# Embedding an image from chunks of 32 channels on four sets of rows, and a bias table whose inner layer is a matmul

## The diff under test

The image lies in eight chunks of 32 channels. In each, partition 32p + c holds channel c's rows that are p modulo 4, so that 128 partitions are 32 channels on four sets of rows, and a contraction of the embed is over 32 channels and the four row offsets. Each chunk has statistics of its own (8 `bn_stats`, one aggregate) and a group chain of its own, with a group matrix that also adds over the four sets. The first 12 statistics of 64 stand ahead of the embed, the others are spread over the planes. The weights are loaded in a matching order.

The table's inner layer is one matmul with 8 contraction rows per 128 hidden units and 504 positions: the weights and positions as high and low parts, the positions laid out on a grid of 8 rows made by 8 sums on 8 partitions. ScalarE and VectorE share 16 ReLUs of 128x1008 that read PSUM. The heads' matmuls write four column groups of 32 output partitions, and the table is stored in two pieces.

All row blocks of the DCT sums are now loaded (32 instead of 25 loads of 512 KB), and GpSimd takes them in quarter steps between weights during the embed. The first two loads of bias are issued after 20 planes instead of after all 32; a window copy stands behind them.

```diff
+CHUNKS = 8
+RELU_ON_VECTOR = (1, 4, 7, 10, 13)
-STATS_AFTER = [2] + [3] * 10
-STATS_DONE_AT = len(STATS_AFTER) - 1
+STATS_AHEAD = 4
+STATS_AFTER = [4, 2, 2, 2, 2, 3, 3, 2] + [2] * 16
+CHAIN_AT = {1: 1, 5: 2, 8: 3, 12: 4, 16: 5, 20: 6, 24: 7}
...
         def embed_plane(e):
-            k, qp = divmod(e, 2)
-            i, nh = divmod(k, 2)
-            return i // 4, i % 4, 2 * qp, nh
+            return e // 4, 2 * (e % 2), e // 2 % 2
...
+            def load_chunk(j, pieces=1):
+                rows = HP // pieces
+                for i in range(pieces):
+                    name = f"x_in{j}" if pieces == 1 else f"x_piece{i}"
+                    for p in range(PT):
+                        sp.dma_start(chunks[32 * p:32 * p + 32, j, W * rows * i:W * rows * (i + 1)].rearrange("c (h w) -> c h w", w=W),
+                                     x[32 * j:32 * j + 32, PT * rows * i + p:PT * rows * (i + 1) - PT + p + 1:PT, :]).then_inc(s[name], 16)
...
-            for k in range(8):
-                load_x(k, 4 if k == 7 else 1)
-                if k == 7:
-                    sp.dma_start(consts[:, :], a["consts"]).then_inc(s["const_in"], 16)
...
+            sp.dma_start(consts[:, 0:256], a["consts"][:, 0:256]).then_inc(s["const_in"], 16)
+            load_chunk(0, 2)
+            load_embed_w(0)
+            load_embed_w(1)
...
+            for i in range(6):
+                load_embed_w(W_SLOTS + 2 * i)
+                load_embed_w(W_SLOTS + 2 * i + 1)
...
+                if i < 4:
+                    load_chunk(4 + i)
+                for h in windows_after.get(i, ()):
+                    load_window(h)
...
-            sp.wait_ge(s["xl_done"], plane_parts(SUBS - 1))
+            sp.wait_ge(s["c_done"], 20)
             load_bias(sp, 0)
+            load_bias(sp, 1)
+            load_window(7)
...
+            def relu(n):
+                act.wait_ge(s["pre_mm"], n + 1)
+                if n >= 6:
+                    act.wait_ge(s["tab_mm"], n // 2 - 2)
+                to, src = relu_operands(n)
+                nc.scalar.activation(to, src, ACT.Relu).then_inc(s["relu_act"], 1)
...
+            relu(1)
+            relu(4)
+            x_stats(0)
+            x_stats(1)
+            for i, n in enumerate(RELU_ON_VECTOR[2:]):
+                relu(n)
+                x_stats(2 * i + 2)
+                x_stats(2 * i + 3)
             x_dev(0)
             x_veps(0)
...
+            def table_hidden(n):
...
+                for b in range(2):
...
+                    ins = nc.tensor.matmul(PS[n % 3][:, 512 * b:512 * b + GRID], w1_turned[:, 128 * kt:128 * kt + 128], rel_grid[:, cb, :],
+                                           start=True, stop=True)
...
+            def table_heads(step):
...
+                for i in range(4):
+                    ins = nc.tensor.matmul(PB[g][32 * i:32 * i + 32, 0:GRID], heads, hid[step % 3][:, i, :],
                                            start=kt == 0, stop=kt == KT - 1)
...
+            table_heads(TAB_PAIRS // 2 - 1)
+            pe.wait_ge(s["group_done"], 2)
+            x_group_mean(0)
+            x_group_var(0)
```

More of the change, by code:

```diff
@@ L30 @@
 KT = CPB // 128
+KT_IN = 3 + 8
 REL = 2 * HP - 1
@@ L177, in build @@
         rstd1 = vec[:, 56:58]
+        mvx = vec_x[:, 0:2 * CHUNKS].rearrange("p (j t) -> p j t", t=2)
+        devx, varx, vepsx, rstdx, negmx, meanx = (vec_x[:, (2 + i) * CHUNKS:(3 + i) * CHUNKS] for i in range(6))
         mean, gneg, centre = vec[:, 60:62], vec[:, 62:64], vec[:, 64:66]
@@ L234, in in_rows, with group_ps, relu_done, grid_ready @@
             return part.rearrange("p (h w) -> p h w", w=WP_)
[L236 to L240, removed]
+        def group_ps(j, what):
+            if j == 0:
+                return PS[1][:, 512 * what:512 * what + 1]
+            at = [e for e in CHAIN_AT if CHAIN_AT[e] == j][0]
+            return centred_ps[at % 2][:, what, 0:1]
         def weights_after(e):
-            moved = {4: 7}
-            return [w for w in range(2, 16) if moved.get(w, 4 * (w // 2 - 1) + 2 + w % 2) == e]
+            return [w for w in range(2, 16) if 4 * (w // 2 - 1) + 2 + w % 2 == e]
         def plane_parts(e):
             return e + 2
[L251 to L258, removed]
+        def relu_done(n):
+            if n in RELU_ON_VECTOR:
+                return s["relu_dve"], RELU_ON_VECTOR.index(n) + 1
+            return s["relu_act"], n + 1 - sum(m < n for m in RELU_ON_VECTOR)
+        def grid_ready(cb):
+            return (s["grid_dve"], cb + 1) if cb < 2 else (s["grid_pool"], cb - 1)
+        def relu_operands(n):
+            step, half = divmod(n, 2)
+            return (hid[step % 3][:, 2 * half:2 * half + 2, :],
+                    PS[n % 3][:, :].rearrange("p (b n) -> p b n", b=2)[:, :, 0:GRID])
+        def grid_operands(cb):
+            shape = [8, TAB_ROWS, REL]
+            return (rel_grid[:, cb, :].rearrange("k (r c) -> k r c", c=REL),
+                    at_row[:, TAB_ROWS * cb:TAB_ROWS * cb + TAB_ROWS].unsqueeze(2).broadcast_to(shape),
+                    at_col[:, :].unsqueeze(1).broadcast_to(shape))
         def un_low_ready(w):
@@ L318, in load_embed_w @@
                     sp.wait_ge(s["embed_mm"], 4 * i + 2 + qp + 1)
-                sp.dma_start(w_raw[:, w % W_SLOTS, :], a["w_embed"][w]).then_inc(s[f"w_in{w % W_SLOTS}"], 16)
+                j, qp = divmod(w, 2)
+                first = 8 * (j // 4) + qp
+                sp.dma_start(w_raw[:, w % W_SLOTS, :], a["w_embed"][first:first + 7:2, 32 * (j % 4):32 * (j % 4) + 32, :])\
+                    .then_inc(s[f"w_in{w % W_SLOTS}"], 16)
             def load_un_w(w):
@@ L349, in load_window @@
+            sp.dma_start(vec[:, 0:12], a["columns"]).then_inc(s["columns_in"], 16)
+            load_chunk(1)
+            load_embed_w(2)
+            load_embed_w(3)
+            sp.dma_start(consts[:, 256:], a["consts"][:, 256:]).then_inc(s["rest_in"], 16)
+            load_chunk(2)
+            load_chunk(3)
             def load_window(h):
-                src = bass.AP(d_tab.tensor, h * REL * REL, [[1, WP_], [REL, REL], [1, WP_]])
+                src = bass.AP(d_tab.tensor, h * TAB_STEPS * GRID, [[1, WP_], [REL, REL], [1, WP_]])
@@ L351, in load_window @@
                 sp.dma_start(d_win[h], src).then_inc(s[f"win_out{h}"], 16)
[L353 to L358, removed]
+            windows_after = {1: (0,), 2: (1,), 3: (2,), 4: (3, 4), 5: (5, 6)}
+            for i in range(6):
+                load_embed_w(W_SLOTS + 2 * i)
+                load_embed_w(W_SLOTS + 2 * i + 1)
+                if i == 0:
+                    sp.wait_ge(s["tab_out"], 16 * TAB_GROUPS)
+                if i == 2:
+                    sp.wait_ge(s["tab_mm"], TAB_GROUPS * KT)
+                    sp.dma_start(w_qkv[:, :, :], a["w_qkvt"].rearrange("(k p) o -> p k o", p=128)).then_inc(s["wqkv_in"], 16)
+                    sp.dma_start(w_proj[:, :, :], a["w_projt"].rearrange("(k p) o -> p k o", p=128)).then_inc(s["wproj_in"], 16)
+                if i < 4:
+                    load_chunk(4 + i)
+                for h in windows_after.get(i, ()):
@@ L450, in _ @@
             nc.gpsimd.memset(power, -0.5).then_inc(s["power_done"], 1)
-            pool.wait_ge(s["pre_done"], 2 * KT)
-            for cb in range(TAB_STEPS):
-                if cb >= len(hid):
-                    pool.wait_ge(s["tab_mm"], cb - len(hid) + 1)
-                for kt in range(KT - 1 if cb < HID_ON_VECTOR else KT):
-                    nc.gpsimd.tensor_tensor(*hidden_units(cb, kt), ALU.add).then_inc(s["hid_pool"], 1)
+            nc.gpsimd.memset(at_row[:, REL:REL + 1], 0.0).then_inc(s["zeros_done"], 1)
+            pool.wait_ge(s["zeros_done"], 2)
+            pool.wait_ge(s["prep_done"], 8)
+            for cb in range(2, TAB_STEPS):
+                nc.gpsimd.tensor_tensor(*grid_operands(cb), ALU.add).then_inc(s["grid_pool"], 1)
+            for n in range(ROW_SLOTS):
+                load_rows(pool, n)
             def weight_low(w, n):
@@ L463, in weight_low, with rstd_x, store_table @@
                                         w_high[:, w % W_SLOTS, :].bitcast(f32), ALU.subtract).then_inc(s["wl_pool"], 1)
-            def rstd_x(ch):
-                pool.wait_ge(s["veps_done"], ch + 1)
-                nc.gpsimd.tensor_tensor(rstd[:, ch:ch + 1], veps[:, ch:ch + 1], power[:, ch:ch + 1], ALU.pow)\
+            def rstd_x(j):
+                pool.wait_ge(s["veps_done"], j + 1)
+                nc.gpsimd.tensor_tensor(rstdx[:, j:j + 1], vepsx[:, j:j + 1], power[:, 0:1], ALU.pow)\
                     .then_inc(s["rstd_done"], 1)
-            pool.wait_ge(s["power_done"], 1)
-            rstd_x(0)
-            for w in range(2):
-                weight_low(w, w + 1)
+            def store_table(g):
+                pool.wait_ge(s["tab_done"], g + 1)
+                pool.dma_start(bass.AP(d_tab.tensor, 4 * GRID * g, [[GRID, 4], [TAB_STEPS * GRID, 32], [1, GRID]]), tab[:, g, :])\
+                    .then_inc(s["tab_out"], 16)
```

(197 more changed lines are left out.)

250 lines of the change are left out of this document (102 added, 148 removed).

## The computation

```python
def conv_layer(x, ...):                      # x: 256 channels x 128 x 128 on each core
    xr = x.reshape(B, C, Hp, P, Wp, P)       # P = 4, Hp = Wp = 32, N = 1024 tokens
    z = einsum('bchpwq,ocpq->bohw', xr, w_embed) + b_embed
    rel = meshgrid(rh, rw)                   # 63 x 63 relative positions
    table = relu(rel @ cpb_w1.T + cpb_b1) @ cpb_w2.T      # 512 hidden, 8 heads
    bias = table[idx]                        # 8 heads x 1024 x 1024
    # qkv, softmax(q k * scale + bias) v, projection, then the unembed
    return y                                 # 256 x 128 x 128

x = x + conv_layer(gn(x), ...)               # gn: 32 groups of 8 channels
x = x + dct_gate(gn(x), ...)                 # 4 DCT sums of each channel, a small MLP, sigmoid
```

## Baseline

| | |
|---|---|
| median of 3 runs | 512.46 us (510.56 to 513.15) |
| profiled execution | 511.99 us, span of its slowest core 510.2 us |
| spans of the 8 cores | 499.9 to 510.2 us |
| PE busy | 429.4 us (84%) |
| GpSimd (POOL) busy | 346.1 us (68%) |
| VectorE (DVE) busy | 329.2 us (65%) |
| ScalarE (ACT) busy | 260.3 us (51%) |
| moved by DMA | 92.59 MB, mean 181 GB/s |
| DMA packets | 39486, of which 19928 are under 512 bytes |

### Its profile

The page is one execution under the profiler, slowest core; times in us unless marked ns, Lnnn a source line. Parts: engine busy times, 40 slices in busy tenths (PEclk is TensorE's granted clock), DMA queues, the critical chain, the costliest instruction groups (busy, mean ns, idle before and its releaser), DMA issues.

```text
span 510.2 us, 6320 instructions; the slowest of 8 cores (499.9 to 510.2 us)
## 1 busy us (share of the span) xinstructions
PE 429.4 (84%) x2316; PEld 293.9 (58%) x2316; DVE 329.2 (65%) x452; ACT 260.3 (51%) x336; POOL 346.1 (68%) x215
## 2 busy tenths in 40 slices
PE   7899999999989999976999999879999999950000
PEld 4127888788857656543555556528887888840000
DVE  4978993433212667754887787956599999868000
ACT  4669887888412767764876888551010000008300
POOL 5974554999999999999999999999995000000000
PEclk8999888888888888995999999998999999975555
DMA  7999854445338979999767555369721111007998
GB/s 208 328 327 334 292 144 82 83 82 102 84 77 181 235 197 258 225 227 264 232 177 190 128 162 165 125 190 337 279 62 42 41 46 38 1 0 270 355 353 339
DMA packets 39486, 92.59 MB, mean 181 GB/s; under 512 B 19928, under 2 KB 20248, under 8 KB 34456
## 3 DMA queue, kind: packets, MB, share of 16 engines
q1 hardware_dynamic: 35824, 78.95, 53.5%
q0 software_dynamic: 3632, 13.24, 9.6%
HBM read 70.02 MB, written 21.07 MB: 179 GB/s over the span
## 4 chain that ended last, share of the span: by engine, by line
POOL 58%; issue 15%; PE 10%; ACT 5%; DVE 3%; DMA 1%; ACTq 0%; SPq 0%; POOLq 0%; DVEq 0%
POOL dct_sums L527 14%; POOL dct_sums L508 14%; POOL x_rows L510 11%; POOL x_rows L504 11%; PE wide L1068 6%; POOL x_rows L291 3%; PE banks L1051 3%; ACT image L740 3%; POOL w_low L462 2%; POOL dct_sums L519 2%; DMA image<-in_x 1%; DVE bn L765 1%; POOL dct_sums L557 1%; DVE x_split L817 1%; ACT x_split L629 1%
## 5 line engine op out<-in xcount | busy, mean ns | idle before, releaser
L895 DVE CUSTOM_DVE_ANT_0 logit<-wide,bias 128x1024 f32<-128x1024 f32 x64 | 78.2, 1222 | 50.2 <-PE wide L1131 42.1
L684 ACT ACTIVATE prob<-logit,neg_max 128x1024 f32<-128x1024 f32 x64 | 73.6, 1150 | 46.1 <-DVE neg_max L895 46.0
L1068 PE MATMUL wide<-x_split,w_high 128*128 128x512 f32 x256 | 89.2, 434 | 1.5 <-POOL w_low L462 0.9
L1245 PE MATMUL wide<-z,w_high 128*128 128x512 f32 x256 | 80.8, 397 | 0.1
L1143 PEld LDWEIGHTS wide<-consts,prob 128*128 128x128 f32 x512 | 58.6, 146 | 33.1 <-ACT prob L684 26.6
L1143 PE MATMUL wide<-consts,prob 128*128 128x128 f32 x512 | 73.7, 290 | 2.7 <-ACT prob L684 2.0
L527 POOL TENSOR_TENSOR dct_sums<-dct_sums,x_rows 128x1024 f32<-128x1024 f32 x30 | 72.3, 2409 | 0.2
L508 POOL TENSOR_TENSOR dct_sums<-dct_sums,x_rows 128x1024 f32<-128x1024 f32 x30 | 71.7, 2390 | 0.7
L1068 PEld LDWEIGHTS wide<-x_split,w_high 128*128 128x128 f32 x256 | 55.1, 217 | 13.1 <-DVE x_split L817 2.4
L510 POOL TENSOR_TENSOR x_rows<-x_rows,consts 128x1024 f32<-128x1024 f32 x30 | 57.6, 1920 | 2.4
L1131 PE MATMUL wide<-k_stack,q_stack 96*128 96x512 f32 x128 | 48.9, 465 | 7.7 <-DVE neg_max L895 7.7
(11 more groups left out here) (164 smaller groups left out, 651.4 us busy)
## 6 DMA issues: line engine op xcount, KB each, us to landing
image<-in_x SPq DMA_DIRECT2D x23, 1024.0 KB, 17.7
x_out<-image SPq DMA_DIRECT2D x16, 1024.0 KB, 18.2
x_rows<-in_x POOLq DMA_DIRECT2D x25, 512.0 KB, 6.9
image<-in_x SPq DMA_DIRECT2D x16, 512.0 KB, 8.5
bias<-bias_windows SPq DMA_DIRECT2D x32, 240.0 KB, 6.2
w_raw<-in_w_embed SPq DMA_DIRECT2D x16, 256.0 KB, 2.9
w_raw<-in_w_unembed SPq DMA_DIRECT2D x16, 256.0 KB, 2.6
late_parts<-late SPq DMA_DIRECT2D x4, 512.0 KB, 6.6
```

The costliest lines, as they stand in the source:

```text
L684: nc.scalar.activation(prob[:, t % 2, :], logit[:, t % 2, :], ACT.Exp, bias=mn[:, t:t + 1], scale=-1.0, accum_out=total[:, t:t + 1]).then_ ...
L895: nc.vector.tensor_tensor_reduce(out=logit[:, t % 2, :], in0=score_ps[:, :], in1=bias[:, h % 2, off:off + N], scale=1.0, scalar=3.0e38, op ...
L1068: ins = nc.tensor.matmul(PS[oh][:, 512 * nh:512 * nh + 512], parts[wt][:, q, 128 * oh:128 * oh + 128], x_split(e)[:, xt, q, :], start=e in ...
L1245: ins = nc.tensor.matmul(un_ps[g % 2][:, 512 * q:512 * q + 512], parts[wt][:, ch, q, :], z2[:, zt, ch, 512 * nh:512 * nh + 512], start=ch ...
```

## Forecast, written ahead of the run

The wait for table and first statistics was to bound the start, then TensorE the embed. An earlier first plane (9 us) and earlier bias loads (2 us) summed to 11 us, so 501.5 us, range 495 to 509.5 us.

## Measured

Slower: a run takes 9.1% more time than it did.

The changed kernel takes 557.8 us (median of 4 runs, 557.3 to 559.6) against 512.16 us before (4 runs): 1.091 times as long, with a 95% interval of 1.086 to 1.097. The forecast was 501.5 us. The profiled execution after took 557.27 us, with a span of 555.5 us on its slowest core, against 511.99 and 510.2 us.

The account below looks back on a forecast made before the run.

Parts of the forecast that it names:

- the embed's 101 us of matmuls: Embed: all 384 matmuls, 0.264 us each, take about 101 us on TensorE, which bounds the stage before and after.
- the first statistics need 2.1 MB: Start of the kernel: the first statistics need 2.1 MB instead of 8.4 MB, 7 us at 315 GB/s.
- The way to be slower that was named: Embed: transfers with small pieces reach only about 190 GB/s, 16 us a chunk against TensorE's 12.7; 516 us; slower had 0.07.
- the table of the kernel before ends at 35.5 us: Bias table before the change: its matmuls end the chain's table part at 35.5 us, ahead of the first plane at 38.2.
- the new table ends at 26 us and the first plane starts at 29 us: Ahead of the embed: 16 ReLUs remain, some 16 us from about 9.5 us; first plane 9 us earlier than 38.2.
- the earlier bias loads give 1 to 3 us: Stretch from 160 us, DMA share 1.01: two first bias loads (2 MB, 6 us) leave it, gaining 1 to 3 us.
- the last stores stay as they are: End of the kernel: the last stores are unchanged by the change.
- the 9 us at the start: Ahead of the embed: the first normalised plane starts at about 29 us instead of 38.2, 9 us earlier.

## Afterwards

### Why the prediction was wrong

The forecast was 11 us faster; the kernel came out 45.6 us slower. The main cause is the rate of the loads in the embed, in two parts that the diff shows and that were not priced. First, each transfer of the image writes 32 neighbouring partitions, and with such transfers the DMA engines moved two thirds as much in the same busy time: a share of 0.84 was 174 GB/s, where before 0.99 was 315 GB/s. Second, each load of embed weights has a source with an outermost dimension of 4. In a run whose image loads had that form, the DMA share was 0.26 at 103 GB/s, as if 4 of the 16 engines moved them; that the same four carry the weights on top of their part of the image is read from that. With row set p of channel c on partition 4c + p alone, the embed ended at 167.3 us in place of 196.8 us; with whole weight blocks alone at 164.5 us; with both at 155.0 us (144.0 us before the change). So 42 of the 53 us that the embed's end moved are these two. The time of the whole kernel was 534.3 us with both.

Point by point:

- That the embed's 101 us of matmuls stay, and that TensorE bounds the stage as before: this is the step that failed. The matmuls did stay (90.9 us of busy time in the main group, 89.2 us before), but TensorE no longer bounded the stage. It was busy for 7.49 us of 20 in one window, VectorE waited 43.8 us for the image, and the embed took 157.2 us from its first plane in place of 107.1.
- That the first statistics need 2.1 MB, which take 7 us at 315 GB/s: the rate was carried over from transfers to 128 partitions. The eight chunks were in by 162.6 us, some 20 us each with the weights and row loads among them. The first chunk itself was not what the start waited for.
- The way to be slower that was named, that the transfers hold the embed up, was right in kind and wrong in cause and size: it put them down to pieces of 512 bytes, at 190 GB/s, with 516 us and a small chance. The 516 us follow from no sum there: eight chunks at 16 us each and the last one's 12.7 us of matmuls end at about 143 us, near the 145 us of the kernel before. With rows that lie together in DRAM, and so no such pieces, the kernel took 569.2 us, the embed ended no earlier (208.4 us), and a full DMA share still moved 197 GB/s, so the pieces were not the cause. With the two loads mended the pieces stayed, and their packets fell from 45 to 31 ns in the mean.
- That the table of the kernel before ends at 35.5 us: that is where the piece of the chain ends. Eight more of its matmuls ran behind it, until 39.3 us, and did not hold up the first plane at 38.2 us.
- That the new table ends at 26 us and the first plane starts at 29 us: missed, by 11 and 14 us. The sum priced ScalarE's ReLUs and took TensorE as free. With 8 contraction rows the granted clock fell to 0.50, a step of the table took 3.8 us and TensorE bounded the table until 37.2 us. With zeros in the other 120 rows the clock stayed at 1.00 and the table ended at 26.1 us, the time that was forecast. The first plane then started at 34.0 us, since VectorE's order puts two statistics of the second chunk, which waited 5.2 us for the image, ahead of the first chunk's shift.
- That the earlier bias loads give 1 to 3 us: right in direction, and its size is open. Before, VectorE waited for bias during attention on each of the 8 cores, for 0.5 to 7.6 us; in the changed kernel for at most 2.0 us, with both loads mended on none, and with the table's contraction mended as well on three, for up to 4.9 us. What that is worth in time is not shown, since the clocks of these runs differ in that stage.
- That the last stores stay as they are: they took 49.2 us, and 49.3 us before.

One part of the loss came back by itself: attention took 13.2 us less. On the profiled core 7.6 us of waiting for bias are gone, and the clock was 1.00 from 200 us on; how the 13.2 us divide is not shown. That the earlier idle time of TensorE caused the higher clock is only argued.

With the two loads and the contraction mended, the kernel took 516.0 us, against 511.4 us for the kernel before on the same chip, and the embed ended at 145.6 us, still not ahead of the 144.0 us before: of the 9 us at the start, 4.4 us were won, and VectorE still waited 20.6 us for the image. Two causes are in view and were not taken apart. The rate is still lower: a DMA share of 0.93 moved 227 GB/s from 80 to 100 us, and the packets of 512 bytes took 62 ns per KB, against 51 ns per KB for the 8 KB packets before. And the loads of later chunks stand behind loads of weights that wait for planes of the embed: SyncE stood still for 4.4 us from 43.9 us on.

### What to carry to other kernels

When a change alters the shape of a load, price the load anew: look at how many and which partitions one transfer writes, and at the outermost dimension of both sides, before bytes are divided by the rate of another shape. A DMA share near 1 with two thirds of the GB/s, or a share near 4/16 while an engine waits for data, are the two signs in the profile. A matmul with few contraction rows can be cheap in columns and still cost nearly twice its time through the clock; here, zeros in the unused rows brought the table's end from 37.2 to 26.1 us.

### What the runs showed that was not expected

- Packets of 512 bytes took 45 ns to partitions 32p to 32p + 31, and 33 ns to every fourth partition, with the same count, size and source.
- Transfers to all 128 partitions whose source had an outermost dimension of 4 moved 103 GB/s at a DMA share of 0.26, and made the slowest kernel of the study, 642.9 us.
- TensorE full of matmuls over 8 rows ran at the 1.2 GHz level from 16 to 32 us; the same matmuls over 128 rows, 120 of them zero, ran at 2.4 GHz.
